# Graph attention with residual and layer norm: wider feature copies, the bias addition behind unit 26, another split of flags

### What is the reference?

```python
h_prime = (x @ weight.T).reshape(n, heads, f_out)          # n = 8192, heads = 4, f_out = 32
alpha_src = jnp.sum(h_prime * att_src, axis=-1)
alpha_dst = jnp.sum(h_prime * att_dst, axis=-1)
C = alpha_src[None, :, :] + alpha_dst[:, None, :]
adj_t = adj_matrix.T[..., None]
tau = adj_t * jnp.exp(jnp.maximum(0.2 * C, C))
att_weights = tau / jnp.sum(tau, axis=1, keepdims=True)
z = jnp.einsum('mnh,nhf->mhf', adj_t * att_weights, h_prime)
x = _layernorm(x + z.reshape(n, heads * f_out) + bias, axis=-1)
```

### What does the change do?

The features of four tiles, not two, are copied by one ScalarE instruction, with each tile pair in a bank at half a bank's distance, and one signal per chunk of four. Amid these copies ScalarE makes eight flags (both of its flags for units 0 to 3) where it made six. The bias is added to the residual behind unit 26, where it was behind unit 7. In the second pass VectorE makes 48 flags where it made 40; in the first its share stays at 50. In the second pass the last three units, not two, are multiplied block by block, and the groups of output blocks are of 2, 3 and 3, where they were of 3, 3 and 2.

```diff
+    HSTEP = BANK // 2
-    EDGE = [1, 2]
+    EDGE = [1, 3]
-    EARLY_SIGNS = ((9, 0), (13, 0), (17, 1), (21, 1), (25, 2), (29, 2))
+    EARLY_SIGNS = ((4, 0), (6, 0), (7, 1), (9, 1), (10, 2), (12, 2), (13, 3), (15, 3))
-    BIAS_AT = 7
+    BIAS_AT = 26
-    EARLY_SIGNED = 3
+    EARLY_SIGNED = 4
-    GROUPS = [(0, 3), (3, 3), (6, 2)]
+    GROUPS = [(0, 2), (2, 3), (5, 3)]
     def vector_pairs(k):
         if k < UNITS:
             return PAIRS[:1] if k > 4 and k % 2 else PAIRS[:2]
-        if k < UNITS + 12:
-            return PAIRS[:1]
-        return PAIRS[:2] if k % 5 in (0, 2) else PAIRS[:1]
+        if k < UNITS + 5 or k >= TOTAL - 3:
+            return PAIRS[:2]
+        return PAIRS[:1] if k < UNITS + 14 or k % 2 else PAIRS[:2]
...
                 if c >= HBANKS // 2:
-                    pe.wait_ge(h_copied, 2 * (c - HBANKS // 2 + 1))
+                    pe.wait_ge(h_copied, c - HBANKS // 2 + 1)
...
-                    last = nc.tensor.matmul(ps[:, HBANK + (2 * c + j // 2) % HBANKS, j % 2 * DCOLS:j % 2 * DCOLS + cols],
+                    last = nc.tensor.matmul(ps[:, HBANK + (2 * c + j // 2) % HBANKS, j % 2 * HSTEP:j % 2 * HSTEP + cols],
                                             x_all[:, t * P:(t + 1) * P], w_rhs[:, 0:cols], start=True, stop=True)
-                    if j % 2:
-                        last.then_inc(h_ready, 1)
+                last.then_inc(h_ready, 1)
...
-            for n in range(2 * CHUNKS):
-                act.wait_ge(h_ready, n + 1)
-                tiles = ps[:, HBANK + n % HBANKS, 0:2 * DCOLS].rearrange("p (t w) -> p t w", t=2)
...
-                nc.scalar.copy(hp[:, :, 2 * n * RW:(2 * n + 2) * RW].rearrange("p s (t w) -> p t s w", t=2),
+            for c in range(CHUNKS):
+                act.wait_ge(h_ready, c + 1)
+                b0 = HBANK + 2 * c % HBANKS
+                tiles = ps[:, b0:b0 + 2, :].rearrange("p b (t w) -> p (b t) w", t=2)
...
+                nc.scalar.copy(hp[:, :, c * CH * RW:(c + 1) * CH * RW].rearrange("p s (t w) -> p t s w", t=CH),
                                tiles[:, :, 0:ROW].rearrange("p t (s w) -> p t s w", s=PASSES)).then_inc(h_copied, 1)
...
                 for at, k in EARLY_SIGNS:
-                    if at == n:
+                    if at == c:
...
-                dve.wait_ge(h_copied, 2 * (c + 1))
+                dve.wait_ge(h_copied, c + 1)
...
-                    dve.wait_ge(dcol_copied, BLKS // 2)
+                    dve.wait_ge(dcol_copied, BLKS // CH)
```

More of the change, by code:

```diff
@@ L320, in _ @@
             nc.tensor.matmul(ps[:, 1, 0:MAXIMA], ones[:, :], mx_diag[:, :], start=True, stop=True).then_inc(mxa_ready, 1)
-            pe.wait_ge(h_copied, 2 * CHUNKS)
+            pe.wait_ge(h_copied, CHUNKS)
             spread_target(6, 6)
@@ L400, in _ @@
             turn = 0
-            for n in range(2 * CHUNKS):
-                act.wait_ge(h_ready, n + 1)
-                tiles = ps[:, HBANK + n % HBANKS, 0:2 * DCOLS].rearrange("p (t w) -> p t w", t=2)
-                if 2 * n < BLKS:
-                    nc.scalar.copy(d_col[:, :, 2 * n:2 * n + 2].rearrange("p h t -> p t h"), tiles[:, :, ROW:DCOLS]).then_inc(dcol_copied, 1)
-                nc.scalar.copy(hp[:, :, 2 * n * RW:(2 * n + 2) * RW].rearrange("p s (t w) -> p t s w", t=2),
+            for c in range(CHUNKS):
+                act.wait_ge(h_ready, c + 1)
+                b0 = HBANK + 2 * c % HBANKS
+                tiles = ps[:, b0:b0 + 2, :].rearrange("p b (t w) -> p (b t) w", t=2)
+                if c * CH < BLKS:
+                    nc.scalar.copy(d_col[:, :, c * CH:(c + 1) * CH].rearrange("p h t -> p t h"), tiles[:, :, ROW:DCOLS]).then_inc(dcol_copied, 1)
+                nc.scalar.copy(hp[:, :, c * CH * RW:(c + 1) * CH * RW].rearrange("p s (t w) -> p t s w", t=CH),
                                tiles[:, :, 0:ROW].rearrange("p t (s w) -> p t s w", s=PASSES)).then_inc(h_copied, 1)
-                if n % 2 and n // 2 in DBC_AFTER:
-                    copy_target(2 * DBC_AFTER.index(n // 2), 2 - 2 * DBC_AFTER.index(n // 2))
+                if c in DBC_AFTER:
+                    copy_target(2 * DBC_AFTER.index(c), 2 - 2 * DBC_AFTER.index(c))
                 for at, k in EARLY_SIGNS:
-                    if at == n:
+                    if at == c:
                         j, h = scalar_pairs(k)[turn % 2]
@@ L849, in _ @@
             pool.wait_ge(reduced, len(XLOADS))
-            pool.wait_ge(h_ready, 2 * CHUNKS)
+            pool.wait_ge(h_ready, CHUNKS)
             pool.wait_ge(dbc_ready, 2 * HEADS)
```

### Where does the old version spend its time?

One profiled execution on the slowest core, in us unless ns is written; L12 is line 12 of the kernel. 1 busy time (PEld: TensorE's weight loads), 2 busy tenths in 40 slices (PEclk: granted clock), 3 DMA queues, 4 the chain that ended last, 5 costly groups with the idle time before them and its releaser, 6 DMA issues.

```text
span 256.1 us, 7394 instructions; the slowest of 8 cores (251.9 to 256.1 us)
## 1 busy us (share of the span) xinstructions
PE 211.2 (82%) x3301; PEld 203.4 (79%) x3301; DVE 207.6 (81%) x312; ACT 206.0 (80%) x247; POOL 26.7 (10%) x55
## 2 busy tenths in 40 slices
PE   8999796970009999999999998979799999999900
PEld 7588385970009999999999998979699999999900
DVE  3589999910069999999999739998999999994493
ACT  2589579970009999999999999999999999996321
POOL 2027685000000000000000000000000000000021
PEclk9999999996557999999999999999999999999985
DMA  6989999999999999999400202020202020200011
GB/s 122 276 286 63 75 84 83 100 97 100 98 86 88 86 87 81 83 86 83 45 3 0 45 4 45 3 42 3 39 9 46 3 42 7 41 3 3 3 31 51
DMA packets 9632, 16.20 MB, mean 63 GB/s; under 512 B 1024, under 2 KB 3328, under 8 KB 9600
## 3 DMA queue, kind: packets, MB, share of 16 engines
q0 software_dynamic: 5616, 10.28, 44.4%
q1 hardware_dynamic: 3840, 5.31, 8.0%
q10 hardware_dynamic: 144, 0.13, 0.1%
HBM read 38.47 MB, written 0.52 MB: 152 GB/s over the span
## 4 chain that ended last, share of the span: by engine, by line
ACT 36%; DMA 25%; PE 22%; DVE 9%; issue 4%; SPq 2%; POOL 1%; POOLq 0%; DVEq 0%
ACT mask L392 33%; PE ps L358 14%; DMA x_res<-in_x_own 13%; PE ps L354 7%; DMA adj_low<-in_adj 7%; DMA x_all<-in_xT 5%; SPq L257 2%; ACT vals L432 2%; DVE mask L521 2%; DVE mask L532 2%; ACT hp L443 1%; DVE vals L627 1%; DVE fbuf L638 1%; DVE hp L736 1%; POOL adj_low L837 0%
## 5 line engine op out<-in xcount | busy, mean ns | idle before, releaser
L358 PE MATMUL ps<-vals,mask 128*128 128x132 f16 x2048 | 181.5, 220 | 0.0
L392 ACT ACTIVATE mask<-d_bc,s_all 128x1024 fp8e4<-128x1024 f32 x166 | 175.1, 1166 | 0.0
L358 PEld LDWEIGHTS ps<-vals,mask 128*128 128x128 fp8e4 x2048 | 159.9, 97 | 0.0
L354 PE MATMUL ps<-vals,adj_low 128*128 128x132 f16 x512 | 91.4, 223 | 28.3 <-DVE mask L532 28.3
L354 PE MATMUL ps<-vals,x_all 128*128 128x132 f16 x512 | 89.6, 221 | 0.0
L354 PEld LDWEIGHTS ps<-vals,adj_low 128*128 128x128 fp8e4 x512 | 49.7, 97 | 29.6 <-DVE mask L532 27.5
L521 DVE TENSOR_SCALAR mask<-d_bc,neg_s 128x1024 fp8e4<-128x1024 f32 x90 | 65.3, 746 | 0.0
L354 PEld LDWEIGHTS ps<-vals,x_all 128*128 128x128 fp8e4 x512 | 49.2, 96 | 0.0
L532 DVE SCALAR_TENSOR_TENSOR mask<-mask,adj_low 128x1024 int32<-128x1024 int32 x32 | 39.0, 1219 | 6.9 <-ACT mask L392 6.8
L532 DVE SCALAR_TENSOR_TENSOR mask<-mask,x_all 128x1024 int32<-128x1024 int32 x32 | 39.0, 1220 | 3.5 <-ACT mask L392 3.5
L432 ACT CAST vals<-fbuf 128x1056 f16<-128x1056 f32 (+1 forms) x9 | 9.1, 1015 | 22.0 <-DVE fbuf L638 22.0
(11 more groups left out here) (87 smaller groups left out, 74.4 us busy)
## 6 DMA issues: line engine op xcount, KB each, us to landing
adj_low<-in_adj POOLq DMA_DIRECT2D x16, 256.0 KB, 27.9
x_all<-in_adj POOLq DMA_DIRECT2D x16, 256.0 KB, 66.3
x_all<-in_xT SPq DMA_DIRECT2D x6, 512.0 KB, 10.7
vals<-fbuf POOLq DMA_DIRECT2D x7, 264.0 KB, 2.9
x_all<-in_xT SPq DMA_DIRECT2D x4, 256.0 KB, 9.2
x_res<-in_x_own SPq DMA_DIRECT2D x1, 512.0 KB, 32.5
out<-y SPq DMA_DIRECT2D x2, 192.0 KB, 2.0
w_in<-in_weights ACTq DMA_DIRECT2D x1, 128.0 KB, 2.8
```

Of the source, the lines that this page charges most:

```text
L354: nc.tensor.matmul(ps[:, b, HP * 2 * PW:SETS * 2 * PW].rearrange("p (l h v) -> p l h v", l=2, h=HP), adj_unit(u)[:, j, m], v.rearrange("p ...
L358: last = nc.tensor.matmul(ps[:, b, h * 2 * PW:(h + 1) * 2 * PW].rearrange("p (l w) -> p l w", l=2), mask8[:, k % NMASK, h, j, m], v[:, :, ...
L392: return nc.scalar.activation(mask8[:, k % NMASK, h, j, :], d_bc[:, i * HP + h, :], ACT.Sign, bias=s_all[:, at:at + 1], saturate=False)
```

### How long did it take before?

| | us |
|---|---|
| median of the timed runs | 259.23 |
| the profiled execution, its own time | 257.85 |
| its span, slowest of 8 cores (251.9 to 256.1) | 256.1 |
| TensorE busy (3301 matmuls) | 211.2 |
| VectorE busy | 207.6 |
| ScalarE busy | 206.0 |

### Faster or slower?

The kernel now needs 7.7% less time.

The changed kernel took 239.56 us (median of 4 runs, 239.26 to 239.62) where the kernel before took 259.87 us (4 runs); the ratio is 0.9231, 95% interval 0.9187 to 0.9275, so 7.7% less. The profiled execution took 239.62 us, with a span of 237.9 us on its slowest core, where before it was 256.1 us: 18.2 us of span are to be explained. (The profiled execution of before, 257.85 us, is the shortest on record of that kernel, whose other runs that count took 257.98 to 260.51 us; so the 18.2 us fall some 2 us short of the difference of the medians.) Unless it says otherwise, a number of a trace is that of the slowest core. (Many lines of the code are numbered one higher than before: the pack, L532 of before, is L533.)

What follows compares the result with a forecast made beforehand. The prediction took VectorE's in-order wait for residual rows, which stops all three engines, as the bound. From 259.2 us it took 16.5 (first pass) and 4 (second pass), giving 238.7; it predicted 238 us, range 232 to 244.

Steps and rivals of the forecast that it cites:

- Pack 7 would come at 55.7 us, not 77.4: First pass: with the residual wait gone, the pack of unit 7 follows the two products, 21.7 us earlier.
- The lead would be cut, because adjacency lands at one unit per 3.1 to 3.2 us: First pass: adjacency loads keep the DMA engines full until about 124 us, with unit 31 landing near 125 us.
- The first pass would end near 130 us, 16.5 us earlier: End of the first pass: near 130 us where it ended near 146.5 us, a gain of 16.5 us.
- Evening out the flags would give 4 us in the second pass: Second pass: 8 flags move, taking 9.3 us off ScalarE and putting 6.0 on VectorE; an estimated 4 us kept.
- The end would be unchanged: End of the kernel, after the second pass: no change claimed beyond the other terms, so no gain.
- Wider copies would pay for two more early flags: Early feature copies on ScalarE: copying wider pays for two more early flags, net effect about nil.
- The rival: pack 7 stalls until about 72 us for adjacency instead: First pass: the residual wait also hid a wait for adjacency, so time stays near 258 us; chance of same 0.03.

### Why was the prediction right?

The main cause of the outcome is the one forecast. In the kernel before, VectorE stood for 20.5 us at the addition of the bias to residual rows that landed at 72.7 us, and since it works in program order, no flags were packed with adjacency meanwhile, and TensorE and ScalarE ran dry behind it. Moving that addition behind unit 26, alone, took the kernel from 259.1 to 244.8 us; putting it back into the changed kernel brought 253.1 us and a wait of 21.4 us. VectorE ran nothing for the 20.5 us behind the waiting addition. That VectorE works off its queue strictly in order is also what the Trainium skill states ("PSUM — Partial Sum Buffer", section Engine vs sequencer instructions); the trace agrees, with these 20.5 us.

*Pack 7 would come at 55.7 us, not 77.4.* Right: 55.93 us. (Before, the trace has it begin at 76.19 us; 77.4 was when it ended, so the lead was 20.3 us and not 21.7.)

*The lead would be cut, because adjacency lands at one unit per 3.1 to 3.2 us.* Right: from unit 12 to unit 30, packs that waited for a landing came 3.14 us a unit apart, where packs came every 2.72 us before, and of the lead of 20.3 us at unit 7 this left 9.9 us at unit 31. VectorE had 7.4 us of new waits for adjacency. With the loads of 16 of the 32 units left out, a unit took 2.90 us and the kernel 233.0 us. (The working given for the rate is short of a term: the medians of the two halves of the loads, 27.9 and 66.3 us from issue to landing, alone make 38.4 us for 16 units, 2.4 us each; only with the issues, 17.4 to 28.4 us and 33.1 to 41.5 us, some 13 us apart, do they make 3.2 us.)

*The first pass would end near 130 us, 16.5 us earlier.* Too much: it ended at 133 us, 12.9 us earlier. The term took the landing of the last unit, near 125 us, as almost the end of the pass. In fact the pack of unit 30 was released by its landing at 126.7 us, and VectorE still had to pack it, make two flags, do a remainder and a product (1.25 us each) and pack unit 31, which began at 131.5 us, before TensorE could finish. And 3.0 of the 12.9 us come from something that the forecast doesn't name: in the kernel before TensorE, started late, trailed the last pack by 3.5 us, and now it closes 0.5 us behind it.

*Evening out the flags would give 4 us in the second pass.* Too much: 2.5 us, 97.1 to 94.6. ScalarE did stop holding VectorE up: 10.2 us of waits for ScalarE's flags before (9.5 of them behind the first pass), none among the changed kernel's waits. But then the next limits stand close by: the chain of waits that ended last runs through VectorE, busy without a gap, from 133 to 165 us, and through TensorE alone from 180 to 210 us, where moving flags gives nothing more. The 2.5 us are the flags': with the bias move alone the second pass took 97.0 us, and with two units instead of three multiplied block by block and groups of 3, 3 and 2 blocks put back into the changed kernel it still took 94.6 or 94.7 us on seven of eight cores.

*The end would be unchanged.* Wrong. With three units instead of two multiplied block by block, and a first group of two blocks instead of three, the first group's sums are ready 5.9 us ahead of TensorE's last product and not 3.1; VectorE's chain of 16.0 us starts that much earlier, and the end takes 10.1 instead of 12.9 us. Putting both back into the changed kernel cost 3.2 us (242.8 against 239.56).

*Wider copies would pay for two more early flags.* About right, if anything a little too kind: copying is busy for 9.4 us instead of 11.1, two flags cost about 2.1 (11 of them in an unbroken row took 11.56 us), and the first pack began at 27.2 to 28.9 us on the cores of the four kernels with the wide copies, 26.6 to 27.5 us on those of the two without. No kernel was run with the copies alone, so their own worth stays open within about 1 us.

*The rival: pack 7 stalls until about 72 us for adjacency instead.* It named the traffic that matters, but had its size wrong: pack 7 waited for nothing, the first wait for adjacency came at unit 12, near 70 us, and lasted 0.8 us.

So the mechanism was right, and the closeness of the number, 238 us forecast and 239.56 us measured, is in part luck: the terms erred both ways, 16.5 + 4 + 0 forecast against 12.9 + 2.5 + 2.8 us of span measured, and their sum was 2.3 us too large, while the kernel before took 1.4 us more in the median that the forecast starts from (259.23 us) than in the profiled execution.

### What carries over to other kernels?

When a wait on an in-order engine is taken away, ask next at what rate the thing behind it can be fed: here a 20.5 us wait bought 12.9 us, chiefly because the loads that were hidden behind it became the pace of the pass. A last landing isn't the end of a stage; add the work that the slowest engine still does behind it. An end that is a serial chain on one engine gets shorter when its first input is ready earlier, even if no work is taken out of it.

### What did the runs show of the hardware that was not expected?

The stretch of 100 us at a DMA share of 1.0 shows only some 70 to 105 GB/s on the page, which looks low. That figure counts what is written to the core; the page's line on HBM, the chip's memory, counts what is read; first the changed kernel, then the run with half of the adjacency:

```profile
HBM read 38.47 MB, written 0.52 MB: 164 GB/s over the span
```

```profile
HBM read 21.69 MB, written 0.52 MB: 96 GB/s over the span
```

Sixteen units fewer are 16.78 MB less, 1.05 MB read for each 256 KB written, since the loads turn four-byte floats into single bytes; at one unit in 3.14 us that is 334 GB/s read, with all eight cores loading. The Trainium skill ("HBM Reference", section Specifications (TRN2)) gives about 358 GB/s as a core's share when both cores of a pair stream; the trace's 334 lies 7% below it. Whether memory or the conversion sets this rate wasn't tried.

In that same traffic the 512 KB of residual rows took 32.5 us from issue to landing before and 34.5 us in the changed kernel, while the 512 KB pieces of the features, loaded ahead of it, took a median of 10.7 and 10.9 us.

TensorE's granted clock was 0.50 (1.2 GHz) from 60 to 75 us in the kernel before, when it had stopped, and 0.82 on average from 75 to 90; in the changed kernel it was 1.00 throughout that time. On VectorE, busy without a gap from 75 to 135 us, this cost nothing: the packs of units 7 to 31 came every 2.72 us before, the stretch at 0.82 included. On TensorE it did: from 77.5 to 80.4 us three matmuls took 0.33 us, and 0.174 us behind that, so about 1.4 us were lost (an estimate from these two figures), close to half of the 3.0 us by which it trailed the last pack more than in the changed kernel.
